# VectorE sums the squares of q and k before it multiplies them by the cosine table

## The chip, the cores and the metric

The kernel runs on one core of a Trainium2 chip. The metric is the device time in microseconds from the start to the end of one execution. Three runs of the kernel before gave 4605.73, 4609.78 and 4610.02 us, so the median is 4609.78 us.

The engines are named as in the profile: PE is TensorE (PEld its weight loads), DVE is VectorE, ACT is ScalarE, POOL is GpSimd and SP is SyncE. L754 is line 754 of the kernel before.

## The reference

`x` is 8 batches of 512 tokens with 128 channels, all in f32. A first causal attention with 16 heads of 8 channels and a layer norm come first. Then six layers follow, each of which is a local attention with 16 heads of 64 channels in windows of 32 tokens, and a gated feed-forward. A last residual sum and layer norm end the kernel. The part that the change touches is this one:

```python
q = l2norm(q) * qs;  k = l2norm(k) * ksc          # per head: t / max(norm(t), 1e-12)
q = q * cos * scale + rotate_half(q) * sin * scale
k = k * cos * inv   + rotate_half(k) * sin * inv
out = local_attention(q, k, v)
for i in range(6):
    x = attn_layer(shift_tokens(x), ...) + x
    x = ffn_layer(shift_tokens(x), ...) + x
```

The kernel multiplies by the tables first and by the reciprocal of the norm last, since the norm is one number per token and head.

## The kernel before

The six layers over eight batches are 48 iterations. Each iteration is cut into 8 units: two halves of the heads (8 heads each) times four tiles of 128 tokens. That makes 384 units, numbered `n`; `u = n % 8` is a unit's place in its iteration. Every engine runs its own program, written out by hand as `step(n)` for n = 0, 1, 2, ..., and the engines meet only through semaphores. An engine works its instructions off in order, so a waiting instruction holds up everything behind it on that engine. Step n works on several units at once: the projection of unit n, the scores of unit n-1, the softmax and the values of unit n-2, and the transposed output of unit n-3. The feed-forward of an earlier iteration is spread in small pieces over the steps by `ff(n, spot)`. Its pieces at v = 4 fall into the steps with u = 4, and so on; pieces at v = 8 to 10 fall into u = 0 to 2 of the iteration after.

In step n the engines do this around the change:

- PE projects q and k of unit n (L1067), turns the output `on` of unit n-3 (L1075, helper line L889), projects the values (L1083), runs a piece of feed-forward, and turns k and q of unit n-1, `qkr`, as soon as DVE has written it (`norm_done`, helper line L889). It then turns the softmax `pr` of unit n-2, runs another piece, computes the scores of unit n-1 (L1112, L1120) and the product with the values of unit n-2 (L1132), and runs a last piece. In the steps with u = 4 the piece after the values is L1192, the mean of the layer norm. It waits for `y_added`, the two residual sums of DVE (L815, L816).
- ACT computes the exponential of unit n-2 (L511), copies q and k of unit n out of PSUM into `raw` (L524, `raw_done`) and squares them from PSUM into `sq` (L527, `sq_done`). After that it copies the transposed tiles (L534, L546, L549, L554) and the values (L562).
- POOL multiplies `raw` by the sine table into `qs_` (L394, `sin_done`), then waits for `red_done`, clamps the sums of squares (L402) and takes the power -0.5 (L405, `rn_done`).
- DVE sums the exponentials (L730, L733), multiplies `raw` by the cosine table into `qc` (L747, `cos_done`), sums the squares (L754, `red_done`), adds the sine part to `qc` (L762, `add_done`), takes the maximum of the scores of unit n-1 and subtracts it (L770, L774, `sub_done`), divides the output of unit n-2 (L782, `o_done`), and multiplies `qc` by the reciprocal norm (L789, `norm_done`). The ff pieces are between these. In steps with u = 7 the sums of the exponentials come after L754.

Of the kernel before, what the change touches and what calls it, by code (L numbers as in the profile page):

```python
# [23 lines left out]
ALU = mybir.AluOpType  # L24
ACT = mybir.ActivationFunctionType
AX = mybir.AxisListType
# [77 lines left out]
def unit_of(n):  # L104
    it, u = divmod(n, UNITS)
    return it // B, it % B, it, u, u // NT, u % NT
# [8 lines left out]
def need(eng, sem, value):  # L115

    if isinstance(value, int) and value <= 0:
        return
    eng.wait_ge(sem, value)  # L119


def build(nc, x, wq1_d, wk1_d, wv1_d, wqkv_d, qs_d, ks_d, wo_d, lng_d, lnb_d, w1_d, b1_d, w2_d, b2_d,
          rot_d, masks_d, ident_d, parts_d, out):
    with ExitStack() as ctx:
        def sb(name, shape, dt=F32):
            return ctx.enter_context(nc.sbuf_tensor(name, shape, dt))

        def sem(name):
            return ctx.enter_context(nc.semaphore(name))
# [51 lines left out]
        sq, raw, qc, qs_ = (heads_qk[:, i * 2 * HH * D:(i + 1) * 2 * HH * D].rearrange("p (h d) -> p h d", d=D)  # L181
                              for i in range(4))
        kz = heads_qk[:].bitcast(F16).rearrange("p (g r t) -> p g r t", g=G1, r=GH)
        ss = sb("ss", [P, 2 * HH])
# [49 lines left out]
        proj_done, v_done, raw_done, sq_done, v_copied = sem("proj_done"), sem("v_done"), sem("raw_done"), sem("sq_done"), sem("v_copied")  # L234
        vwin_in = (sem("vwin_in_even"), sem("vwin_in_odd"))
        red_done, clamp_done, rn_done, cos_done, sin_done, add_done, norm_done, tab_done = (
            sem("red_done"), sem("clamp_done"), sem("rn_done"), sem("cos_done"), sem("sin_done"), sem("add_done"), sem("norm_done"),
            sem("tab_done"))
# [363 lines left out]
        def _(dve):  # L602
# [125 lines left out]
            def sums(m2):  # L728
                dve.wait_ge(exp_done, m2 + 1)
                nc.vector.tensor_reduce(lsum[:], pr[:], AX.X, ALU.add).then_inc(sum_done, 1)  # L730
                dve.wait_ge(sum_done, m2 + 1)
                need(dve, o_done, m2)
                nc.vector.reciprocal(rl[:], lsum[:]).then_inc(rl_done, 1)  # L733

            def step(n):
                l, b, it, u, hf, j = unit_of(n)
                m, m2 = n - 1, n - 2
                late = u == 7 and n >= 2 * UNITS - 1
                ff(n, 0)
                if 0 <= m2 < N and not late:  # L740
                    sums(m2)
                if n < N:

                    dve.wait_ge(raw_done, n + 1)
                    dve.wait_ge(tab_done, l + 1)
                    need(dve, norm_done, n)
                    nc.vector.tensor_tensor(qc.rearrange("p (a h) d -> p a h d", a=2),  # L747
                                            raw.rearrange("p (a h) d -> p a h d", a=2),
                                            tab[:, l % 2, 2 * j, :].rearrange("p (a o d) -> p a o d", a=2, o=1)
                                            .broadcast_to([P, 2, HH, D]),  # L750
                                            ALU.mult).then_inc(cos_done, 1)
                    dve.wait_ge(sq_done, n + 1)
                    need(dve, clamp_done, n)
                    nc.vector.tensor_reduce(ss[:], sq, AX.X, ALU.add).then_inc(red_done, 1)  # L754
                if 0 <= m2 < N and late:
                    sums(m2)
                ff(n, 1)
                if n < N:

                    dve.wait_ge(cos_done, n + 1)  # L760
                    dve.wait_ge(sin_done, n + 1)
                    nc.vector.tensor_tensor(qc.rearrange("p h (t f) -> p h t f", t=2),  # L762
                                            qc.rearrange("p h (t f) -> p h t f", t=2),
                                            qs_.rearrange("p h (t f) -> p h t f", t=2)[:, :, ::-1, :],
                                            ALU.add).then_inc(add_done, 1)
                ff(n, 2)
                if 0 <= m < N:

                    dve.wait_ge(s_done, m + 1)
                    nc.vector.tensor_reduce(mx[:], SB_.rearrange("p (h k) -> p h k", k=2 * WIN), AX.X,  # L770
                                            ALU.max).then_inc(max_done, 1)
                    dve.wait_ge(max_done, m + 1)
                    need(dve, exp_done, m)
                    nc.vector.tensor_tensor(sm[:], SB_.rearrange("p (h k) -> p h k", k=2 * WIN),  # L774
                                            mx[:].unsqueeze(2).broadcast_to([P, HH, 2 * WIN]),
                                            ALU.subtract).then_inc(sub_done, 1)
                if 0 <= m2 < N:

                    dve.wait_ge(pv_done, m2 + 1)
                    dve.wait_ge(rl_done, m2 + 1)  # L780
                    need(dve, ot_done, m2)
                    nc.vector.tensor_tensor(on[:], OB.rearrange("p (h d) -> p h d", d=D),  # L782
                                            rl[:].unsqueeze(2).broadcast_to([P, HH, D]), ALU.mult).then_inc(o_done, 1)
                if n < N:

                    dve.wait_ge(rn_done, n + 1)
                    dve.wait_ge(add_done, n + 1)
                    need(dve, qt_done, n)
                    nc.vector.tensor_tensor(qkr[:], qc, rn[:].unsqueeze(2).broadcast_to([P, 2 * HH, D]),  # L789
                                            ALU.mult).then_inc(norm_done, 1)  # L790
                ff(n, 3)
# [60 lines left out]
            for n in range(N + LAG):  # L852
                step(n)
# [413 lines left out]
```

## Time and profile before

| what | us |
| --- | --- |
| median of three runs | 4609.78 |
| the profiled execution | 4613.13 |
| its span, first to last instruction | 4611.3 |
| PE busy (89% of the span) | 4105.2 |
| DVE busy (85%) | 3919.5 |
| ACT busy (64%) | 2961.0 |
| POOL busy (58%) | 2696.8 |

The time of the profiled execution is the span plus what lies around it. Busy time is a mean over the whole kernel: the first attention takes the first part of the span, the 384 units run from about 590 us to about 4540 us, and the last norm comes at the end. An engine can be busy and yet be held up by another inside an instruction, because the duration of an instruction in the profile runs from its start to its end, with any stall in it.

### The profile page before, as it was taken

The page shows a single profiled execution, that of the slowest core. Times are in us where ns is not written, and L with a number is a line of the kernel's source. Part 1 is how long each engine was busy: PE and PEld are TensorE (multiplying, and loading weights), DVE is VectorE, ACT ScalarE, POOL GpSimd, SP SyncE. Part 2 cuts the span into 40 slices and gives each one's busy share as a digit, 9 for nine tenths or more (in the row PEclk, how much of TensorE's full clock was granted, in tenths as well). Part 3 has the DMA queues.
Part 4 walks back from the last instruction along what each step waited for, and adds up shares of the span by engine and source line. Part 5 has one row for each costly group of instructions (what it writes and reads, how often), then busy time and mean ns, then how long its engine had stood idle before and what let it go on. Part 6 is the DMA issues. An engine that isn't in the chain of part 4 may idle for free.

```text
span 4611.3 us, 108243 instructions
## 1 busy us (share of the span) xinstructions
PE 4105.2 (89%) x41611; PEld 2445.9 (53%) x41611; DVE 3919.5 (85%) x4816; ACT 2961.0 (64%) x4794; POOL 2696.8 (58%) x1239
## 2 busy tenths in 40 slices
PE   7888869999999999999999998999989999999995
PEld 3444445555555555555555555555555555555553
DVE  5566578999989888899898989989899898988985
ACT  4444456766667666676666667667676676766663
POOL 1000066666666666666666666676666666666662
PEclk9899989999999999999999999999999999999997
DMA  2000012222222222222222222222222222222221
GB/s 58 5 2 5 1 40 48 51 51 48 62 61 49 49 49 51 67 53 53 50 48 55 61 56 49 48 50 64 58 49 53 48 48 66 57 50 48 48 50 34
DMA packets 107722, 218.74 MB, mean 47 GB/s; under 512 B 34550, under 2 KB 51572, under 8 KB 107252
## 3 DMA queue, kind: packets, MB, share of 16 engines
q1 hardware_dynamic: 107252, 212.27, 19.8%
q8 instruction: 319, 5.23, 0.5%
q14 instruction: 151, 1.24, 0.1%
HBM read 21.33 MB, written 2.10 MB: 5 GB/s over the span
## 4 chain that ended last, share of the span: by engine, by line
POOL 52%; issue 47%; POOLq 1%; DVE 0%; PE 0%; ACT 0%; DVEq 0%; ACTq 0%
POOL heads_qk L394 23%; POOL rn L405 21%; POOL cl L402 7%; POOL frs L387 1%; POOLq L119 1%; PE banks L1067 0%; POOL stream L358 0%; POOL kT L359 0%; DVE y L675 0%; POOL tab L378 0%; DVE heads_qk L747 0%; POOL qv L365 0%; POOL oT L366 0%; POOL rs L422 0%; POOL rs L371 0%
## 5 line engine op out<-in xcount | busy, mean ns | idle before, releaser
L394 POOL TENSOR_TENSOR heads_qk<-heads_qk,tab 128x1024 f32<-128x1024 f32 x384 | 1103.3, 2873 | 341.6 <-ACT heads_qk L524 333.6
L405 POOL TENSOR_TENSOR rn<-cl,neghalf 128x16 f32<-128x16 f32 x384 | 1164.6, 3033 | 32.0
L747 DVE TENSOR_TENSOR heads_qk<-heads_qk,tab 128x1024 f32<-128x1024 f32 x384 | 801.3, 2087 | 42.0 <-ACT heads_qk L524 34.4
L402 POOL TENSOR_SCALAR cl<-ss 128x16 f32<-128x16 f32 x384 | 335.5, 874 | 793.9 <-DVE ss L754 793.9
L789 DVE TENSOR_TENSOR qkr<-heads_qk,rn 128x1024 f32<-128x1024 f32 x384 | 488.9, 1273 | 305.1 <-POOL rn L405 305.1
L1067 PE MATMUL banks<-wqkv,stream 128*128 128x512 f32 x1536 | 739.9, 604 | 1.7 <-ACT stream L465 1.3
L546 ACT ACTIVATE kT<-banks 64x512 f32<-64x512 f32 x768 | 454.7, 592 | 378.9 <-PE banks L889 369.4
L511 ACT ACTIVATE pr<-sm 128x512 f32<-128x512 f32 x384 | 241.8, 630 | 644.3 <-DVE sm L774 643.7
L524 ACT ACTIVATE heads_qk<-banks 128x1024 f32<-128x1024 f32 x384 | 393.7, 1025 | 220.9 <-PE banks L1067 213.4
L1120 PE MATMUL banks<-kT,qT 128*32 128x128 f32 x12288 | 418.0, 276 | 101.7 <-ACT qT L549 82.4
L889 PEld LDWEIGHTS banks<-ident,qkr 128*128 128x128 f32 x3072 | 371.9, 146 | 251.0 <-issue 174.3
L1120 PEld LDWEIGHTS banks<-kT,qT 128*32 128x32 f32 x12288 | 325.6, 110 | 330.2 <-ACT kT L546 325.9
L762 DVE TENSOR_TENSOR heads_qk<-heads_qk 128x1024 f32<-128x1024 f32 x384 | 463.9, 1208 | 2.4 <-POOL heads_qk L394 2.4
L754 DVE TENSOR_REDUCE ss<-heads_qk 128x16 f32<-128x1024 f32 x384 | 463.9, 1208 | 0.0
L562 ACT ACTIVATE p_vwin<-banks 64x512 f32<-64x512 f32 x768 | 451.7, 588 | 9.6
L889 PE MATMUL banks<-ident,qkr 128*128 128x128 f32 x3072 | 430.9, 283 | 29.6 <-DVE qkr L789 25.1
L1067 PEld LDWEIGHTS banks<-wqkv,stream 128*128 128x128 f32 x1536 | 280.7, 190 | 319.8 <-issue 318.0
L1147 PE MATMUL banks<-oT,wo 128*128 128x512 f32 x768 | 421.3, 631 | 1.7 <-DVE fh L798 1.1
L1083 PE MATMUL banks<-wqkv,stream 128*64 128x256 f32 x3072 | 417.0, 392 | 0.0
L1132 PE MATMUL banks<-qv,pT 128*32 128x128 f32 x6144 | 413.9, 273 | 0.0
L1132 PE MATMUL banks<-p_vwin,pT 128*32 128x128 f32 x6144 | 403.4, 273 | 0.0
L527 ACT ACTIVATE heads_qk<-banks 128x1024 f32<-128x1024 f32 x384 | 390.8, 1018 | 0.0
(135 smaller groups left out, 7144.2 us busy)
## 6 DMA issues: line engine op xcount, KB each, us to landing
qv<-p_vwin SPq DMA_DIRECT2D x1344, 128.0 KB, 2.4
qv<-p_vwin SPq DMA_DIRECT2D x192, 64.0 KB, 2.0
wqkv<-in_L_ffn_Wqkv_dram SPq DMA_DIRECT2D x12, 768.0 KB, 5.1
wo<-in_L_ffn_Wo_dram SPq DMA_DIRECT2D x6, 512.0 KB, 4.1
xin<-in_L_attn_x_dram SPq DMA_DIRECT2D x8, 256.0 KB, 2.8
w<-in_L_ffn_W_dram SPq DMA_DIRECT2D x6, 341.0 KB, 3.3
out_dram<-y SPq DMA_DIRECT2D x4, 256.0 KB, 2.3
out_dram<-xin SPq DMA_DIRECT2D x4, 256.0 KB, 2.3
```

The source lines that it names most:

```text
L394: pool.tensor_tensor(qs_.rearrange("p (a h) d -> p a h d", a=2), raw.rearrange("p (a h) d -> p a h d", a=2), tab[:, l % 2, 2 * j + 1, :].r ...
L402: pool.tensor_scalar(cl[:], ss[:], 1e-24, None, ALU.max).then_inc(clamp_done, 1)
L405: pool.tensor_tensor(rn[:], cl[:], neghalf[:], ALU.pow).then_inc(rn_done, 1)
L546: nc.scalar.activation(kT[rows, :, r, PAD + mj * P:PAD + (mj + 1) * P], KB[rows, :].rearrange("p (h t) -> p h t", t=P), ACT.Copy).then_inc ...
L747: nc.vector.tensor_tensor(qc.rearrange("p (a h) d -> p a h d", a=2), raw.rearrange("p (a h) d -> p a h d", a=2), tab[:, l % 2, 2 * j, :].r ...
L754: nc.vector.tensor_reduce(ss[:], sq, AX.X, ALU.add).then_inc(red_done, 1)
L762: nc.vector.tensor_tensor(qc.rearrange("p h (t f) -> p h t f", t=2), qc.rearrange("p h (t f) -> p h t f", t=2), qs_.rearrange("p h (t f) - ...
L789: nc.vector.tensor_tensor(qkr[:], qc, rn[:].unsqueeze(2).broadcast_to([P, 2 * HH, D]), ALU.mult).then_inc(norm_done, 1)
L889: return nc.tensor.transpose(dst, src, ident[:])
L1067: last = nc.tensor.matmul(QK[:, i, :], stream[:, batch(b, at, P)], wqkv[:, i * INNER + hf * 512:i * INNER + hf * 512 + 512], start=True, s ...
L1120: last = nc.tensor.matmul(SB_[32 * w:32 * w + 32, h * P:(h + 1) * P].rearrange("p (r k) -> p r k", r=2), qT[:, h, 32 * w:32 * w + 32], kT[ ...
L1132: last = nc.tensor.matmul(OB[32 * w:32 * w + 32, h * P:(h + 1) * P], pT[:, h, 32 * w:32 * w + 32], v[:, (2 * (m2 % NT) + w // 2) * HP + h] ...
```

## The change

In DVE's `step(n)` the sum of the squares L754, with its two waits, moves ahead of the product with the cosine table L747. Nothing is added or removed, and no other engine's program is touched.

```diff
@@ -741,6 +741,9 @@
                     sums(m2)
                 if n < N:
 
+                    dve.wait_ge(sq_done, n + 1)
+                    need(dve, clamp_done, n)
+                    nc.vector.tensor_reduce(ss[:], sq, AX.X, ALU.add).then_inc(red_done, 1)
                     dve.wait_ge(raw_done, n + 1)
                     dve.wait_ge(tab_done, l + 1)
                     need(dve, norm_done, n)
@@ -749,9 +752,6 @@
                                             tab[:, l % 2, 2 * j, :].rearrange("p (a o d) -> p a o d", a=2, o=1)
                                             .broadcast_to([P, 2, HH, D]),
                                             ALU.mult).then_inc(cos_done, 1)
-                    dve.wait_ge(sq_done, n + 1)
-                    need(dve, clamp_done, n)
-                    nc.vector.tensor_reduce(ss[:], sq, AX.X, ALU.add).then_inc(red_done, 1)
                 if 0 <= m2 < N and late:
                     sums(m2)
                 ff(n, 1)
```

## Rows read from the trace of the kernel before

**Rows 1.** The page: busy time of each engine, and shares of the chain of waits

```profile
PE 4105.2 (89%) x41611; PEld 2445.9 (53%) x41611; DVE 3919.5 (85%) x4816; ACT 2961.0 (64%) x4794; POOL 2696.8 (58%) x1239
POOL 52%; issue 47%; POOLq 1%; DVE 0%; PE 0%; ACT 0%; DVEq 0%; ACTq 0%
```

**Rows 2.** Busy time by stretch: u = 3, u = 4, u = 7, one iteration

```profile
core 0: us, PE busy (x) PEld busy (x) DVE busy (x) ACT busy (x) POOL busy (x), PEclk, DMA share, GB/s
1605.05:1614.96 9.91, 9.84 (x101) 5.71 (x100) 8.73 (x10) 6.39 (x10) 7.42 (x3) 1.00 0.24 55
1614.96:1626.92 11.96, 8.92 (x105) 5.84 (x103) 10.52 (x15) 7.04 (x12) 9.37 (x4) 1.00 0.13 29
1645.32:1657.16 11.84, 9.91 (x104) 5.80 (x101) 10.36 (x12) 10.27 (x15) 8.66 (x4) 1.00 0.22 51
1595.26:1676.45 81.19, 74.40 (x795) 45.12 (x791) 73.54 (x83) 55.96 (x86) 55.50 (x26) 1.00 0.22 50
```

**Rows 3.** Timeline of PE, u = 4 (start, us, instruction, [idle before <-releaser])

```profile
1620.54 1.12 PE L1192 MATMUL banks<-stream,mean_w 128*128 128x512 f32 x2 [2.11 <-DVE stream L816]
```

**Rows 4.** Timeline of DVE, from u = 3 into u = 4

```profile
1609.96 2.55 DVE L747 TENSOR_TENSOR heads_qk<-heads_qk,tab 128x1024 f32<-128x1024 f32 x1
1612.44 1.21 DVE L754 TENSOR_REDUCE ss<-heads_qk 128x16 f32<-128x1024 f32 x1
1613.57 1.21 DVE L762 TENSOR_TENSOR heads_qk<-heads_qk 128x1024 f32<-128x1024 f32 x1
1617.94 1.23 DVE L789 TENSOR_TENSOR qkr<-heads_qk,rn 128x1024 f32<-128x1024 f32 x1 [1.24 <-POOL rn L405]
1619.79 0.70 DVE L816 TENSOR_TENSOR stream<-banks,stream 64x512 f32<-64x512 f32 x1
```

**Rows 5.** Timeline of POOL, u = 3

```profile
1608.07 3.36 POOL L394 TENSOR_TENSOR heads_qk<-heads_qk,tab 128x1024 f32<-128x1024 f32 x1
1613.73 1.16 POOL L402 TENSOR_SCALAR cl<-ss 128x16 f32<-128x16 f32 x1 [2.30 <-DVE ss L754]
1614.97 2.93 POOL L405 TENSOR_TENSOR rn<-cl,neghalf 128x16 f32<-128x16 f32 x1
```

**Rows 6.** Timeline of DVE and POOL, u = 4 and u = 5

```profile
1624.34 1.22 DVE L762 TENSOR_TENSOR heads_qk<-heads_qk 128x1024 f32<-128x1024 f32 x1
1631.12 1.21 DVE L754 TENSOR_REDUCE ss<-heads_qk 128x16 f32<-128x1024 f32 x1
1633.88 1.21 DVE L762 TENSOR_TENSOR heads_qk<-heads_qk 128x1024 f32<-128x1024 f32 x1
...
1624.12 2.93 POOL L405 TENSOR_TENSOR rn<-cl,neghalf 128x16 f32<-128x16 f32 x1
1630.02 3.40 POOL L394 TENSOR_TENSOR heads_qk<-heads_qk,tab 128x1024 f32<-128x1024 f32 x1 [0.25 <-ACT heads_qk L524]
1633.38 0.69 POOL L402 TENSOR_SCALAR cl<-ss 128x16 f32<-128x16 f32 x1
1634.16 3.73 POOL L405 TENSOR_TENSOR rn<-cl,neghalf 128x16 f32<-128x16 f32 x1
```

**Rows 7.** Timeline of ACT, u = 4

```profile
1616.87 1.02 ACT L524 ACTIVATE heads_qk<-banks 128x1024 f32<-128x1024 f32 x1
```

**Rows 8.** Who waited for L816 and for L837 (us, times)

```profile
  PE banks L1192: 96.9, 48
...
  PE banks L1140: 23.7, 48
```

**Rows 9.** Busy time by stretch: the loop, and a u = 4 at lower clock

```profile
700.00:4500.00 3800.00, 3493.40 (x36720) 2125.43 (x36718) 3420.82 (x3876) 2592.04 (x3989) 2572.81 (x1166) 0.99 0.23 53
2515.54:2528.67 13.13, 10.61 (x105) 6.92 (x103) 10.84 (x15) 7.12 (x12) 9.52 (x4) 0.87 0.29 87
```

**Rows 10.** Timeline of POOL and DVE in the first iteration

```profile
635.52 2.35 POOL L394 TENSOR_TENSOR heads_qk<-heads_qk,tab 128x1024 f32<-128x1024 f32 x1
635.57 3.39 DVE L789 TENSOR_TENSOR qkr<-heads_qk,rn 128x1024 f32<-128x1024 f32 x1 [1.24 <-POOL rn L405]
```

## The prediction

> **What bounds the kernel now.** I read the page first. PE is busy for 89% of the span and DVE for 85%, yet the chain that ended last runs through neither: POOL has 52% of it, "issue" 47% [rows 1]. The chain shows how close POOL's work is to the loop, but not what a shorter POOL chain is worth. So next I cut one iteration of the loop at the starts of PE's projection (L1067) and read busy time by stretch. An iteration takes 81.19 us, with PE busy for 74.40. The 6.79 without PE are not spread evenly. In an ordinary unit (u = 3) PE is busy for 9.84 of 9.91 us; in u = 4 for 8.92 of 11.96; in u = 7 for 9.91 of 11.84 [rows 2]. In the ordinary units, then, PE is the bound, and a faster DVE changes little there. The reader is to see that the value of the change has to be looked for where PE waits for DVE.
>
> There are two such places in an iteration. In u = 4 PE sits idle for 2.11 us until the residual sum L816 has ended [rows 3]; over the kernel this wait is 96.9 us in 48 cases, a mean of 2.02. In u = 6 it waits for L837, 23.7 us in 48 cases, 0.49 each [rows 8]. The pause in u = 7 is ACT's (busy 10.27 of 11.84 us there, with two loads of its function table), and the change doesn't touch it.
>
> Now DVE and POOL around the moved instruction. L747 took 2.55 us in u = 3 [rows 4], against 1.21 to 1.23 for products of the same shape (L762, L789) [rows 4]. POOL's L394 ended at 1608.07 + 3.36 = 1611.43 and L747 at 1612.51, 1.08 later [rows 4, 5]. L747 stood still until POOL's product was through. It works the other way too: L394 itself took 3.36 beside L789, against 2.35 undisturbed [rows 5, 10], and the clamp L402 took 1.16 beside L762 [rows 4, 5]. Two operations of DVE and POOL that each read two large SBUF operands, or start while the other does, go one after the other. The reduction L754 isn't held: it took its usual 1.21 while L394 ran from 1630.02 to 1633.42 [rows 6]. So DVE now idles, inside L747, in a time in which L754 could run.
>
> **The change part by part.** No instruction is added or removed, no DMA or queue is passed, and the work of DVE is the same. What moves:
>
> 1. L754 comes under L394. Squares are ready one L527 after `raw`; L524 starts at 1616.87 and lasts 1.02, so `raw` is there at 1617.89 [rows 7], and a copy of the same shape later, about 1618.8, the squares. L394 needs 2.35 from `raw`, so L754 (1.13 from its start to the next) ends at `raw` + 2.1 and L747 then waits the last 0.3 us for POOL. L747 ends as before, and L762 starts right behind it instead of behind L754: 1613.57 - 1612.44 = 1.13 earlier [rows 4], less 0.11, because L762 now waits for the completion of the instruction directly ahead of it (no overlap of 0.08 and 0.03 between them). Gain at L762: 1.02 us. Where DVE is late already and L394 is over when it comes, L754 and L747 only swap: L762 loses 0.11.
>
> 2. The reciprocal norm. L402 now stands behind L747 and not behind L762. In u = 5 the clamp waited for one DVE product and slipped in ahead of L762: it took 0.69 and L762 kept its 1.21, and L405 then ended 3.73 after 1634.16, which is 2.80 after L762's end [rows 6]. In u = 3 L405 ended at 1617.90, 3.12 after L762's end at 1614.78 [rows 4, 5]. I take the order of u = 5 for all units, a gain of 0.3. The bounds are 0 (L402 finds no gap) and 0.3.
>
> 3. L789 is therefore 1.02 + 0.3 = 1.3 us earlier per unit. In u = 3 it waited 1.24 for L405 [rows 4]; that idle shrinks but stays, since L782 ends earlier as well. The gains add over neighbouring units, because an L789 that is over before `raw` no longer stretches POOL's L394 by 1.0 (3.36 against 2.35): u = 0 to 3 together bring L789 of u = 3 from 1617.94 to about 1615.6. Then L815 and L816 follow, and L816 ends at 1618.2 instead of 1620.49.
>
> 4. PE could start L1192 at 1620.54 - 2.11 = 1618.43 [rows 3]. L816 is there 0.2 earlier. So the whole wait goes, 2.02 on average. Next in the queue are the transposes of `qkr`, ready since 1616.8, and PE is the bound from there on.
>
> 5. In u = 6 L837 stands behind L789, whose forecast gain relative to PE (0.9 of idle before it in u = 5, from point 2) is more than 0.49, so this wait goes also. Here the gain could also be below nothing: L754 ahead of L747 in u = 5, where DVE arrives before the squares, costs 0.95 of waiting that only the hold by L394 repays. Bounds: -0.2 and 0.49. I take 0.49, which is nearest to u = 5 as measured.
>
> 6. The clock. After the pause in u = 4 the granted clock is at its lower level, 1.2 GHz, in some iterations: in the one at 2515.54 u = 4 took 13.13 us at a mean of 0.87, against 11.96 at 1.00 [rows 2, 9]. That is 1.17 per case. Over the loop the mean is 0.99 [rows 9], that is 1 to 3% of 3800 us below full level, some 20 stretches of 3.4 us. If all of them go, it is 23 us; if the pause of u = 7, which stays, draws them, nothing. I take half, 12.
>
> 7. The first iteration has no feed-forward on PE, so DVE and POOL set its pace, and each of its last 7 units gains 1.3 in place of nothing: 9 us. Bounds 0 and 14.
>
> Sum: 47 iterations (in the last, the pieces meet no unit) by 2.02 + 0.49 = 118, and 12, and 9, together 139 us. The profiled execution took 4613.13, so 4474; the median of the runs lies 3.35 below it, so **4471 us**, 3.0% faster. The other waits (transposes of `on` behind L782) I cost at nothing, for PE hides them: they are under 0.2 per unit.
>
> The Trainium skill has a rule that speaks against this ("SBUF — State Buffer", section "SBUF: two separate sides"): VectorE with two SBUF inputs and GpSimd take turns on a shared port pair, whoever starts first holds it for the whole instruction. For L394 and L747 the trace agrees. For L405 it doesn't: it ran from 1624.12 to 1627.05, and L762 beside it from 1624.34 took 1.22 [rows 6].
>
> **The rivals.**
>
> - *The gains don't add up (partial).* L789 of u = 3 gains only its own 1.3, as L402 misses the gap or u = 0 to 2 return theirs. Then 1.3 of the 2.02 goes and L837's wait half: 47 by 1.55 = 73, giving 4537. For it: in ordinary units PE is full [rows 2], so each unit starts anew from PE's time. Against it: it is just this that lets DVE run ahead.
>
> - *L394 overtakes L789 (slower).* POOL goes from L405 straight to the next unit's L394 if `raw` is ready. In the first iteration L394 started at 635.52 and L789 at 635.57 took 3.39, 2.16 too long [rows 10]. In the loop L789 started at 1617.94 and L394 only then [rows 4]; `raw` was there at 1617.89 [rows 7], a tie. If the new order tips it, the transposes of `qkr` are late by some 1.9. It decides from about 1.3 units per iteration on (2.5 / 1.9). With two: 47 by (3.8 - 2.5) = 61 slower, 4671. Against it: L405 ends earlier by 1.3 or more while `raw` hangs on PE, so the tie should tip to L789.
>
> - *L405 holds L762 (slower).* L402 and L405 now come up between L747 and L762. If L405 got in ahead and held DVE for its 2.93, L774 would be late by 3.2 - 1.0 = 2.2, and `raw` with it. In four ordinary units that is 8.8 - 2.5 = 6.3 by 47, or 296 slower: 4906. It is the rule just named applied to L405; the row speaks against it.
>
> - *No effect.* The loop is set by PE and ACT, and u = 4 finds another wait of 2 us (the statistics of the norm, through L822): 4610. Against it: L822's input is L1192 itself.
>
> **How the numbers follow.** Forecast 4471: 0.63, between 4430 (the 139, with 11 more from the clock, 5 from the first iteration, and 0.5 more per iteration from the waits costed at nothing, together 179) and 4510. Partial: 0.22. No effect: 0.06. L394 overtakes: 0.06. L405 holds: 0.03. The range reaches from 4430 to 4545, past the partial case. Below 0.2%, or 9 us, a measurement can't tell from no change: faster 0.85, same 0.06, slower 0.09.
>
> **What would show it.** L747 at most 1.6 us where it took 2.5 to 3.2; L754 never longer than 1.21; L402 near 0.25 or ending with L747, with L762 at 1.21; L789's idle below 1.1; PE's wait before L1192 under 0.3; u = 4 near 9.8 us at clock 1.00; ordinary units still 9.7 to 9.9. The prediction is wrong if PE's busy share in u = 4 doesn't rise, if L789 or L762 is drawn out, or if the ordinary units change by more than 0.3.

## The result, and the profile after

The changed kernel takes 4427.58 us (median of 4 runs, 4425.4 to 4427.7), the one before 4609.38 beside it. The ratio is 0.9606, with a 95% interval of 0.9589 to 0.9623. The change saves 182 us, 3.9%. The forecast was 4471 us with a range of 4430 to 4545. The sign and the mechanism were right. The time lies 2.4 us below the range, since a saving of 139 us was forecast.

The page of the kernel after, against [rows 1] (busy us, share of the span, instructions):

```profile
PE 4035.3 (91%) x41611; PEld 2422.6 (55%) x41611; DVE 3644.5 (82%) x4816; ACT 2961.2 (67%) x4794; POOL 2827.3 (64%) x1239
```

DVE issues the same 4816 instructions and is busy for 275 us less. In nearly all of those us the product with the cosine table had been running on paper and standing still in fact: its mean went from 2087 to 1393 ns, 267 us over the 384 units. POOL is busy for 131 us more, for a reason shown below.

The stretches of the kernel after, cut at the starts of L1067 as in [rows 2] (us, then busy us of PE, PEld, DVE, ACT and POOL, granted clock, DMA share, GB/s): u = 3, u = 4, u = 6 and one iteration.

```profile
1625.35:1635.03 9.68, 9.62 (x100) 5.79 (x99) 8.04 (x10) 6.63 (x11) 7.86 (x4) 1.00 0.25 57
1635.03:1644.87 9.84, 8.78 (x104) 5.92 (x103) 9.12 (x13) 6.77 (x12) 7.27 (x4) 1.00 0.15 35
1653.99:1662.72 8.73, 8.67 (x99) 5.31 (x97) 8.22 (x11) 6.83 (x11) 6.44 (x4) 1.00 0.25 55
1605.98:1684.22 78.24, 73.95 (x791) 45.37 (x790) 67.76 (x85) 55.91 (x86) 57.66 (x26) 1.00 0.23 52
```

The same stretch u = 6 in the kernel before, which [rows 2] doesn't have:

```profile
1636.04:1645.32 9.28, 8.72 (x98) 5.31 (x96) 8.35 (x10) 6.82 (x11) 5.72 (x4) 1.00 0.23 52
```

An iteration went from 81.19 to 78.24 us, and 2.12 of the 2.95 are in u = 4 (11.96 to 9.84). PE's own work in the iteration hardly changed (74.40 and 73.95); its pauses did.

DVE of the kernel after, from u = 3 into u = 4, against [rows 4]. L746 is now the sum of the squares and L750 the product with the cosine table:

```profile
1629.24 1.22 DVE L746 TENSOR_REDUCE ss<-heads_qk 128x16 f32<-128x1024 f32 x1 [0.51 <-ACT heads_qk L527]
1630.37 1.44 DVE L750 TENSOR_TENSOR heads_qk<-heads_qk,tab 128x1024 f32<-128x1024 f32 x1
1631.85 1.22 DVE L762 TENSOR_TENSOR heads_qk<-heads_qk 128x1024 f32<-128x1024 f32 x1
...
1635.89 1.23 DVE L789 TENSOR_TENSOR qkr<-heads_qk,rn 128x1024 f32<-128x1024 f32 x1 [0.55 <-POOL rn L405]
...
1637.74 0.70 DVE L816 TENSOR_TENSOR stream<-banks,stream 64x512 f32<-64x512 f32 x1
```

POOL of the kernel after in u = 3, against [rows 5]:

```profile
1628.37 2.36 POOL L394 TENSOR_TENSOR heads_qk<-heads_qk,tab 128x1024 f32<-128x1024 f32 x1 [1.73 <-ACT heads_qk L524]
1630.70 1.22 POOL L402 TENSOR_SCALAR cl<-ss 128x16 f32<-128x16 f32 x1
1632.01 3.85 POOL L405 TENSOR_TENSOR rn<-cl,neghalf 128x16 f32<-128x16 f32 x1
```

L394 runs from 1628.37 to 1630.73, and L746 inside that time at its usual 1.22. The cosine product waits 0.22 us for the rest of L394 and takes 1.44, where it took 2.55. L402 waits for that product and slips in ahead of L762, which keeps its 1.22. L405 then stands still beside L762 and ends at 1635.86, 2.79 after the end of L762 at 1633.07. Before, that was 3.12. The added busy time of POOL is mostly this: L402 and L405 now wait inside themselves, where POOL used to be idle. Over the kernel they are busy for 128 and 198 us more, while L394, which L789 now holds less often, is busy for 187 us less (its mean went from 2873 to 2386 ns).

Who waited for L816 and for L837 in the kernel after, against [rows 8] (us, times):

```profile
  PE banks L1192: 1.5, 1
...
  PE banks L1140: 0.8, 1
```

Both waits of PE for DVE, 96.9 and 23.7 us before, are gone.

For the whole loop I took the distance between the starts of L524 from unit to unit, and its mean over all iterations but the first. The last column counts the stretches of the granted clock at its lower level, from 700 us to the end of the loop.

| us, by unit | u = 0 | 1 | 2 | 3 | 4 | 5 | 6 | 7 | sum | stretches at the lower clock |
| --- | --- | --- | --- | --- | --- | --- | --- | --- | --- | --- |
| before | 9.80 | 9.66 | 9.85 | 9.85 | 12.49 | 9.04 | 9.39 | 11.86 | 81.93 | 22 |
| after | 9.69 | 9.65 | 9.83 | 9.68 | 9.92 | 9.04 | 8.83 | 11.72 | 78.36 | 0 |

The loop gives 47 x 3.57 = 168 us of the 187.7 between the two profiled executions (4613.13 and 4425.4). The first iteration, from the first L524 to the ninth, was 81.3 us and is 71.1, which gives 10. Another 7.5 lie ahead of the first L524 (at 594.78 and at 587.30), in the first attention, which the change doesn't touch, and 2 behind the last L524. The first 12 units, up to the first L1192, were 122.9 us and are 109.6; 3 of these 13 us belong to the second iteration and are in the 168 already.

### The profile page after: what moved, and what is told of

The parts are those of the page before. It is cut to its first block, busy times and chain, and to the rows that moved or that the text cites. A ratio compares the mean times of both kernels' runs of the same rounds, so it can differ in the third digit from the quotient of the medians.

```text
span 4423.6 us, 108244 instructions
## 1 busy us (share of the span) xinstructions
PE 4035.3 (91%) x41611; PEld 2422.6 (55%) x41611; DVE 3644.5 (82%) x4816; ACT 2961.2 (67%) x4794; POOL 2827.3 (64%) x1239
## 3 DMA queue, kind: packets, MB, share of 16 engines
q14 instruction: 151, 1.24, 0.1%
## 4 chain that ended last, share of the span: by engine, by line
issue 54%; POOL 44%; PE 1%; ACT 1%; DVE 0%; POOLq 0%; DVEq 0%; ACTq 0%
POOL heads_qk L394 19%; POOL rn L405 13%; POOL cl L402 10%; POOL frs L387 1%; PE banks L1067 0%; POOLq L119 0%; PE banks L1120 0%; ACT heads_qk L527 0%; PE banks L1132 0%; ACT kT L546 0%; POOL tab L378 0%; DVE heads_qk L750 0%; DVE heads_qk L762 0%; ACT qT L549 0%; PE banks L1192 0%
## 5 line engine op out<-in xcount | busy, mean ns | idle before, releaser
L394 POOL TENSOR_TENSOR heads_qk<-heads_qk,tab 128x1024 f32<-128x1024 f32 x384 | 916.1, 2386 | 801.6 <-ACT heads_qk L524 800.8
L405 POOL TENSOR_TENSOR rn<-cl,neghalf 128x16 f32<-128x16 f32 x384 | 1362.1, 3547 | 32.0
L1067 PE MATMUL banks<-wqkv,stream 128*128 128x512 f32 x1536 | 739.3, 604 | 1.6 <-ACT stream L465 1.3
L524 ACT ACTIVATE heads_qk<-banks 128x1024 f32<-128x1024 f32 x384 | 393.1, 1024 | 404.9 <-PE banks L1067 402.9
L746 DVE TENSOR_REDUCE ss<-heads_qk 128x16 f32<-128x1024 f32 x384 | 464.2, 1209 | 236.4 <-ACT heads_qk L527 234.0
L789 DVE TENSOR_TENSOR qkr<-heads_qk,rn 128x1024 f32<-128x1024 f32 x384 | 481.6, 1254 | 109.8 <-POOL rn L405 109.8
L750 DVE TENSOR_TENSOR heads_qk<-heads_qk,tab 128x1024 f32<-128x1024 f32 x384 | 534.8, 1393 | 0.0
L402 POOL TENSOR_SCALAR cl<-ss 128x16 f32<-128x16 f32 x384 | 463.5, 1207 | 33.5 <-DVE ss L746 33.4
L889 PEld LDWEIGHTS banks<-ident,qkr 128*128 128x128 f32 x3072 | 354.5, 141 | 226.4 <-issue 205.6
L762 DVE TENSOR_TENSOR heads_qk<-heads_qk 128x1024 f32<-128x1024 f32 x384 | 468.8, 1221 | 8.6 <-issue 0.2
L1067 PEld LDWEIGHTS banks<-wqkv,stream 128*128 128x128 f32 x1536 | 280.8, 191 | 319.7 <-issue 318.0
L889 PE MATMUL banks<-ident,qkr 128*128 128x128 f32 x3072 | 411.7, 275 | 17.7 <-DVE qkr L789 13.2
L480 ACT ACTIVATE p_vwin<-banks 128x256 f32<-128x256 f32 (+3 forms) x512 | 199.7, 439 | 288.7 <-PE banks L959 286.2
```

The source lines that it names most:

```text
L394: pool.tensor_tensor(qs_.rearrange("p (a h) d -> p a h d", a=2), raw.rearrange("p (a h) d -> p a h d", a=2), tab[:, l % 2, 2 * j + 1, :].r ...
L402: pool.tensor_scalar(cl[:], ss[:], 1e-24, None, ALU.max).then_inc(clamp_done, 1)
L405: pool.tensor_tensor(rn[:], cl[:], neghalf[:], ALU.pow).then_inc(rn_done, 1)
L889: return nc.tensor.transpose(dst, src, ident[:])
L1067: last = nc.tensor.matmul(QK[:, i, :], stream[:, batch(b, at, P)], wqkv[:, i * INNER + hf * 512:i * INNER + hf * 512 + 512], start=True, s ...
```

## The experiments

**Where in the iteration the gain is made.** Three kernels have L754 ahead of L747 in some of the units only, and a fourth in the first twelve units. The diff of the first against the kernel before; the others differ in the condition (`u == 3`, `u > 3`, `n < 12`).

```diff
+                    if u < 4:
+                        dve.wait_ge(sq_done, n + 1)
+                        need(dve, clamp_done, n)
+                        nc.vector.tensor_reduce(ss[:], sq, AX.X, ALU.add).then_inc(red_done, 1)
                     dve.wait_ge(raw_done, n + 1)
                     ...
-                    dve.wait_ge(sq_done, n + 1)
-                    need(dve, clamp_done, n)
-                    nc.vector.tensor_reduce(ss[:], sq, AX.X, ALU.add).then_inc(red_done, 1)
+                    if not (u < 4):
+                        dve.wait_ge(sq_done, n + 1)
+                        need(dve, clamp_done, n)
+                        nc.vector.tensor_reduce(ss[:], sq, AX.X, ALU.add).then_inc(red_done, 1)
```

> L754 ahead of L747 only in the units with u = 0 to 3. Theory (the gain is PE's wait before L1192 in u = 4, removed by what DVE gains over u = 0 to 3, and with it the falls of the clock there): the waits in u = 3 and u = 4 go, 47 by (2.12 + 0.23 + 0.05) = 113, the clock gives 26, the first units about 9: 148 less than before, about 4461 us, and PE waits under 0.3 us before L1192. The wait for L837 stays at about 0.5. Rival (the gain is spread over all units, half of them give half): about 4518 us.

Measured: 4488.23 us against 4604.76 before (ratio 0.9744, 0.9728 to 0.9761), 117 less where 148 were expected. By unit, u = 4 gained 2.47 and u = 3 0.17, near the 2.67 (with the clock) and 0.23 expected. PE's wait before L1192 went to 1.5 us, and no stretch at the lower clock was left in the loop. But u = 6 grew from 9.39 to 9.69. PE's wait for the norm's last step, the operation that is L837 in the kernel before (23.7 us there, [rows 8]), rose in this run, where L1140 is line 1145:

```profile
PE banks L1145: 38.3, 48
```

So PE, once it comes earlier out of u = 4, meets DVE late in u = 6. The theory holds for the place and was blind to this return, 0.30 us per iteration, which is 14 of the 31 us by which it missed.

> L754 ahead of L747 only in the units with u = 3. Theory (the gains of u = 0 to 3 add up, and the clock falls only after a pause of about 2 us): L789 of u = 3 is 1.3 to 1.4 earlier, so a pause of 0.7 us is left before L1192; 47 by 1.4 = 66, the clock gives 26 as the pause is short, 2 from the first units: about 4515 us. Rival 1 (the unit ahead of u = 4 does it alone): as with u = 0 to 3, about 4461 us. Rival 2 (the clock doesn't depend on this pause): about 4541 us, with some 20 stretches at the lower clock in the loop.

Measured: 4522.38 us (ratio 0.9810, 0.9793 to 0.9828), 82 less, where the theory expected 94, the first rival 148 and the second 69. The pause before L1192, which is L1197 in this run and the next, is 39.1 us in 43 cases, 0.8 per iteration. No stretch at the lower clock follows it; the only one left lies at 694 us, ahead of the first L1192:

```profile
PE banks L1197: 39.1, 43
```

u = 4 took 10.61 us, so it gained 1.88, of which 1.2 is the shorter wait. Both rivals fall: one unit doesn't do it alone, and the clock does hang on this pause.

> L754 ahead of L747 only in the units with u = 4 to 7. Theory: only the wait for L837 goes, 47 by 0.55 = 26, and about 5 in the first units, while PE's pause before L1192 stays at 2.0 us and the clock falls there as before: about 4579 us. Rival (the gain is spread over all units): about 4518 us.

Measured: 4523.34 us (ratio 0.9824, 0.9802 to 0.9847), 81 less where 31 were expected. The wait for L837 went, as forecast (u = 6 at 8.83). But u = 4 gained 0.78 as well. The wait before L1192 shrank to a mean of 1.7 us, and 10 stretches at the lower clock were left instead of 22:

```profile
PE banks L1197: 82.4, 48
```

The reading is that DVE comes out of u = 7 earlier and keeps a part of that through the four unchanged units up to u = 4; no run shows the carrying by itself. The number is near that of the rival, which spreads the gain over all units, but the table by unit is not: u = 1, 2 and 5 are within 0.05 of the kernel before. The halves give 117 and 81, together 198, more than the 182 of the whole, because both shorten the same pause (2.47 and 0.78 us in u = 4, 2.57 in the whole).

> L754 ahead of L747 only in the first 12 units, up to the first L1192. Theory (of the profiled difference of 22 us up to there, 15 come from the change and 7 from the clock in the first attention, which the change doesn't touch): 15 us less than before, about 4595 us. Rival 1 (the term of the prediction, 9 us): 4600 us. Rival 2 (all 22 are the change's): 4587 us.

Measured: 4593.91 us (ratio 0.9972, 0.9961 to 0.9984), 11 less against 4604.76. In its profile the 12 units from the first L524 took 108.6 us, against 122.9 before, but its first L524 started at 579.2. That start lay between 579 and 595 us in the 14 profiles of this study, with 41 to 99 us at the lower clock in its first 550 us and no edit there; the kernel before has both upper ends. In the medians 11 is between the prediction's 9 and the 15; the 22 is out. The two nearer ones can't be told apart by it, since the runs of this kernel spread from 4581.71 to 4598.93. The stretch in the profile (14.3) speaks for the larger. The two numbers don't mean the same stretch, though: the prediction's 9 us stood for the first iteration alone, and that took 70.0 us here, 11 less than before.

**What the hold is worth.** POOL's sine product is cut to one element per head, in the changed kernel and in the kernel before:

```diff
-                pool.tensor_tensor(qs_.rearrange("p (a h) d -> p a h d", a=2),
-                                   raw.rearrange("p (a h) d -> p a h d", a=2),
-                                   ...
+                pool.tensor_tensor(qs_[:, :, 0:1], raw[:, :, 0:1],
+                                   tab[:, l % 2, 2 * j + 1, 0:1].unsqueeze(1).broadcast_to([P, 2 * HH, 1]),
                                    ALU.mult).then_inc(sin_done, 1)
```

> The changed kernel with POOL's sine product L394 cut to one element per head, so that the rotation is left incomplete; the order of everything stays. Theory (in the loop PE and ACT set the time of the changed kernel, DVE and POOL have slack everywhere): at most 10 us faster than the changed kernel, 4418 to 4428 us, the gain lying in the first units, where PE has no feed-forward. Rival (POOL's product still binds each unit): several tenths of a us in every unit, under 4370 us.

> The kernel before with POOL's sine product L394 cut to one element per head (the rotation is left incomplete), L754 still behind L747. Theory (what the change won back is the time in which POOL's product holds L747): L747 takes 1.21 to 1.25 us without exception, the wait before L1192 goes, and the time is that of the changed kernel to 15 us, 4415 to 4443 us. Rival (the order of L754 itself counts, through POOL's earlier start): the wait before L1192 stays over 1 us and the time over 4520 us.

Measured: 4412.89 us with the new order and 4412.19 with the old one (ratios to before 0.9579, 0.9557 to 0.9601, and 0.9576, 0.9556 to 0.9596). The two agree unit by unit to 0.01 us. In the old order L747, which is line 745 in that run, is never held any more (min/median/max in ns):

```profile
L745 DVE TENSOR_TENSOR heads_qk<-heads_qk,tab x384: 1210/1224/1228, 592.9 to 4321.9; 128x1024 f32<-128x1024 f32 x192
```

Without POOL's product it makes no difference where L754 stands. What the change wins back is the time in which the product holds DVE. And the changed kernel is nearly at the floor that PE and ACT set with their programs in this order: its loop takes 78.36 us per iteration, this one 78.16 without POOL's large product. (The last experiment below changes the order on PE and goes under this floor.) The changed kernel was 12 us slower by the ratios to the kernel before, 15 in the medians, where at most 10 were expected; 9 lie in the loop and 3 in the first iteration.

**POOL's place behind L747.** The prediction took a small gain of 0.3 us per unit from L402 slipping in ahead of L762. Here it may not:

```diff
                 pool.wait_ge(red_done, n + 1)
+                pool.wait_ge(add_done, n + 1)
                 need(pool, rn_done, n)
```

> The changed kernel, with POOL's clamp L402 also waiting until L762 has ended, as it mostly did before the change. Theory (what counts is that L762 is earlier; the earlier start of POOL's chain is a small term): L789 of u = 3 is 0.5 later, L1192 waits 0.3 to 0.4 more: 47 by 0.35 = 16 slower than the changed kernel, about 4444 us. Rival (what counts is that POOL gets its sums earlier): at least a third of the gain returns, over 4485 us.

Measured: 4782.6 us (ratio 1.0381, 1.0364 to 1.0399), slower than the kernel before by 179 and than the changed one by 355. The theory (4444 us) missed it; the rival (over 4485 us) holds as a bound alone. The unit table says where: u = 6 takes 14.64 us in place of 8.83, u = 4 10.94, u = 5 9.61. The timelines of POOL and DVE there:

```profile
1676.98 2.34 POOL L394 TENSOR_TENSOR heads_qk<-heads_qk,tab 128x1024 f32<-128x1024 f32 x1
...
1677.05 3.35 DVE L790 TENSOR_TENSOR qkr<-heads_qk,rn 128x1024 f32<-128x1024 f32 x1 [1.52 <-POOL rn L406]
```

and that of PE:

```profile
1681.11 1.50 PE L1141 MATMUL banks<-fxn,w 128*128 128x512 f32 x2 [3.86 <-DVE fxn L838]
```

L790 is L789 of the other kernels, L838 is L837. This is the second rival of the prediction, and [rows 10] in the loop: POOL ends the reciprocal norm, `raw` of the next unit is there already, and its product starts 0.07 us ahead of L789 and holds it for 2.1 us. PE then pauses for 3.86, and the clock falls, once in each of the 47 iterations after the first. POOL waits longer here than in the kernel before: L789 comes 3.45 us after the end of L762, where it came after 3.16 ([rows 4]) and now comes after 2.82. So the run doesn't measure the 0.3 us; it shows what lies 0.6 us beyond them.

> The changed kernel with L402 waiting for L762 to end (as in the run before, 4783 us), and with POOL's product L394 of a unit also waiting for L789 of the unit ahead. Theory (that run was slow because L394 got ahead of L789 and held it for 2.1 us, with L837 and PE's clock behind it): L789 takes 1.23 throughout, u = 6 falls from 14.6 to under 9.9 us, about 4540 us. Rival (the later reciprocal norm itself costs the time): 4780 us or more, as POOL now waits longer still.

The edit, on top of the last one:

```diff
                 need(pool, add_done, n)
+                need(pool, norm_done, n)
                 pool.tensor_tensor(qs_.rearrange("p (a h) d -> p a h d", a=2),
```

Measured: 4632.0 us (ratio 1.0054, 1.0037 to 1.0070), 151 us faster with one wait more. L789 has a mean of 1252 ns again, against 1523 in the run before, and u = 6 fell from 14.64 to 11.02. The overtaking thus cost 3.3 us per iteration, net of what the guard's own wait costs. The rival is out, but so are the 4540 us: 4.2 us per iteration against the changed kernel stay, in u = 4 (11.22), u = 5 (9.59) and u = 6 (11.02). They belong to the two waits of POOL together, the clamp's and the guard's, and this run doesn't part them.

**The clock.** The kernel before, with products of PE that nobody reads in front of the wait of L1192, to fill the pause:

```diff
-                        pe.wait_ge(y_added, 2 * f + 2)
                         need(pe, ff_added, 2 * f)
                         if bb == 0:
                             pe.wait_ge(be_done, 4 * l + 4)
+                        for _ in range(4):
+                            nc.tensor.matmul(F1, mean_w[:], x1[:, 0:NT, :].rearrange("p t c -> p (t c)"), start=True, stop=True)
+                        pe.wait_ge(y_added, 2 * f + 2)
```

> The kernel before, with four 128x512 products of PE that nobody reads put ahead of the wait of L1192; they write the bank that L1192 overwrites and take 1.7 us of the 2.1 that PE waits there. Theory (the pause makes the clock fall in some 22 iterations, at 1.17 us each): no stretch at the lower clock in the loop, 26 us less than before, 4583 us, though PE has more to do and L1192 starts as late as before. Rival (the falls don't come from the pause): no change, 4609 us, and the stretches stay.

Measured: 4648.62 us (ratio 1.0093, 1.0076 to 1.0110), 45 slower. The expectation took the time of a product wrongly: each is two passes (the profile counts L1192 twice per iteration), so four take 3.4 us and not 1.7, and L1192 came 1.3 us later. Only one stretch at the lower clock was left, at 689 us, ahead of the first L1192. The next run has `range(2)`:

> The kernel before, with two 128x512 products of PE that nobody reads ahead of the wait of L1192 (four took 3.4 us and put L1192 back by 1.3; two take 1.7 of the 2.0 us of waiting). Theory (the pause makes the clock fall): no stretch at the lower clock in the loop, L1192 as late after L816 as before, u = 4 at 11.95 us instead of 12.49: 47 by 0.55 = 26 less than before, about 4579 us. Rival (the falls have another cause): 4604 us, and some 20 stretches.

Measured: 4580.64 us against 4611.03 (ratio 0.9945, 0.9925 to 0.9965). u = 4 took 11.96 us, the one stretch at the lower clock (at 690 us) again lay ahead of the first L1192, and no product of L1192 took over 697 ns. PE still waited for L816. The loop from 700 to 4300 us of the kernel before, which may be put beside [rows 9]:

```profile
700.00:4300.00 3600.00, 3309.28 (x34814) 2013.40 (x34813) 3242.39 (x3671) 2457.24 (x3781) 2436.88 (x1105) 0.99 0.23 53
```

and the same stretch in this run:

```profile
700.00:4300.00 3600.00, 3381.14 (x35202) 2034.31 (x35201) 3260.10 (x3694) 2473.89 (x3806) 2453.96 (x1112) 1.00 0.23 54
```

A kernel with more work on PE is 30 us faster in the medians, of which 22 are in the loop (47 by 81.93 - 81.46). The pause costs more than its length.

**The changed kernel again, and a version that beats both.** In u = 4 of the changed kernel PE has 0.93 us left in which it waits for ACT to copy the transposes. The mean of the norm goes behind these transposes (the diff is against the changed kernel):

```diff
                     last.then_inc(qt_done, 1)
+                ff(n, 3)
                 if 0 <= m2 < N:
                 ...
-                    if v == 3:
+                    if v == 3 and spot < 3:
                         out(f, 5 + spot)
-                    if (v, spot) == (4, 0):
+                    if (v, spot) == (4, 3):
                         pe.wait_ge(y_added, 2 * f + 2)
```

> The changed kernel again, beside the others of this job: 4427 us, within 8, and no stretch at the lower clock in the loop. It is the base for the version with the later mean and for the guarded one.

> The changed kernel, with PE's mean of the layer norm L1192 behind the transposes of qkr in u = 4 instead of ahead of them. There PE pauses 0.93 us for ACT's copies of these transposes; begun 0.9 us earlier, they are ready 0.8 us earlier, and the mean fills the time. Theory (PE's queue is the bound in u = 4 of the changed kernel): u = 4 falls from 9.84 to 9.1 us, 47 by 0.77 = 36 less, about 4391 us, faster than both kernels. Rival (DVE or the squares L578 of the norm bind there as well): less than 15 us, over 4412 us.

Measured: 4428.23 us for the changed kernel (ratio 0.9612, 0.9594 to 0.9630) and 4396.48 for this one (0.9539, 0.9518 to 0.9560), 32 us less. PE in u = 4 of the changed kernel:

```profile
1638.50 1.13 PE L1192 MATMUL banks<-stream,mean_w 128*128 128x512 f32 x2
1639.46 1.04 PE L889 MATMUL banks<-ident,qkr 128*128 128x128 f32 x8
...
1642.07 1.08 PE L1120 MATMUL banks<-kT,qT 128*32 128x128 f32 x32 [0.93 <-ACT qT L549]
```

and of the version with the later mean:

```profile
1632.88 1.37 PE L889 MATMUL banks<-ident,qkr 128*128 128x128 f32 x8
1634.08 1.02 PE L1193 MATMUL banks<-stream,mean_w 128*128 128x512 f32 x2
...
1635.81 1.08 PE L1121 MATMUL banks<-kT,qT 128*32 128x128 f32 x32
```

The pause before the scores is gone, and u = 4 takes 9.08 us instead of 9.92. u = 6 gave back 0.21 (9.04 instead of 8.83). 47 x (78.36 - 77.77) = 28 us of the 32 are in the loop.

## Why the prediction was right or wrong

- *What bounds the kernel.* Right. PE's share in u = 4 rose from 8.92 of 11.96 to 8.78 of 9.84, and the ordinary units moved by 0.17 at most. PE and ACT, in the order of their programs, were the floor, which the two runs without POOL's product show.
- *Step 1, L754 comes under L394.* Right, with its sizes: L747 from 2.55 to 1.44, L754 at 1.22, L762 at once behind it. The two runs without POOL's product show that the hold is the whole of it.
- *Step 2, the reciprocal norm.* Right in size: 2.79 us after L762's end, where 2.80 was taken from u = 5. The rule of the Trainium skill ("SBUF — State Buffer", section "SBUF: two separate sides"), by which L405 could have held L762 throughout, didn't come true: L762 never took more than 1.24 us. What the step had wrong is its weight. It was entered as 0.3 us with a lower bound of nothing, but it also sets which of L789 and L394 comes first, and a run with POOL 0.6 us later is slower than the kernel before.
- *Steps 3 and 4, the gains add up and the wait before L1192 goes.* Right: L816 ended at 1638.44, and PE's wait went from 96.9 to 1.5 us. Changing u = 3 alone took only 1.2 of the 2.0 us. The partial rival (4537) is out.
- *Step 5, L837.* Right: 23.7 to 0.8 us, u = 6 shorter by 0.56.
- *Step 6, the clock.* Mis-sized, 12 us for what measured 26 us: the 22 units u = 4 with a fall took 13.21 us on average and the ordinary ones without it 12.04, so 22 by 1.17. The run with two filler products shows it by itself, as 47 by the 0.53 between 12.49 and 11.96 in u = 4, which is 25. The prediction halved the term out of a doubt whether the pause in u = 7 would draw the falls; it drew none in 47 iterations.
- *Step 7, the first iteration.* 9 us for 10 in the profile (81.3 and 71.1). The even 1.3 us per unit was luck in the sum: by unit the gains go from 0 to 3.6 us. In the kernel before, L394 got ahead of L789 in four units of this iteration ([rows 10] is one of them), in the changed kernel only in the first.
- *The waits costed at nothing.* This step failed most. The prediction said that the transposes of `on` behind L782 lose under 0.2 us per unit and entered zero. In the table the units outside u = 4 and 6 gained 0.11, 0.01, 0.02, 0.17, 0 and 0.14. Each is under 0.2, as it said, but together they are 0.45, which is 21 us over the loop. In u = 3, with 8 of the 21 us, the transposes of `on` started 1.88 us after L1067 before and 1.72 after. In u = 7 and 0 the loss was only in the second iteration of each of the first five layers, where u = 7 took 12.98 us in place of 11.73 and the u = 0 behind it 10.10 in place of 9.69 (8 us), and in the very first u = 0 of the loop (3 us). The prediction had looked at one iteration inside a layer and hadn't seen it. In those five places POOL makes the tables of the next layer (L378), and it starts this product 0.06 us ahead of L789. The kernel before in the tenth iteration:

```profile
1401.73 2.36 POOL L378 TENSOR_TENSOR tab<-rot,qks 128x1024 f32<-128x1024 f32 x1
1401.79 3.37 DVE L789 TENSOR_TENSOR qkr<-heads_qk,rn 128x1024 f32<-128x1024 f32 x1 [1.24 <-POOL rn L405]
1405.22 1.09 PE L889 MATMUL banks<-ident,qkr 128*128 128x128 f32 x8 [1.57 <-DVE qkr L789]
```

This is the mechanism of the second rival, five times in both kernels. In the changed one L378 still holds L789 (3.38 us), but L789 comes earlier against PE, which waits 0.80 us for it in place of 1.57, and a wait of 1.26 for the next `on` is gone.
- *The sum.* 118 + 12 + 9 = 139 us, against 168 + 10 = 178 in the parts that the change touches. Of the difference of 39 the waits at nothing make up 21, the clock 14, step 5 some 3 and step 7 some 1. The profiled executions differ by 187.7, of which 7.5 are the first attention's doing; the medians differ by 182.
- *The range.* Its lower end had 11 us for the clock, 5 for the first iteration and 0.5 us per iteration for the waits at nothing, 179 in sum. The clock and the waits at nothing came true whole or nearly so (14 and 21 us for margins of 11 and 24), so the end of the range was close to the true sum and not a bound on it.
- *L394 overtakes L789.* In the loop of the changed kernel it didn't happen, as forecast, since L405 ends well ahead of `raw`. Its price was put at 1.9 us per unit; where it was made to happen, in one unit per iteration, it cost 3.3 net of the guard's wait, and PE's clock fell with it.

## What to carry to other kernels

A long duration of a cheap instruction can be a wait for another engine inside it. Compare it with the same shape elsewhere, see what ends just ahead of it, and put something in the gap that isn't held. Read what it is worth at the places where the bounding engine waits, and over many iterations, with the odd ones among them (here the second of each layer, where another engine has a table to make). Add up the small waits before calling them nothing: here each was under 0.2 us per unit, and together they made an eighth of the gain in the loop. And look at the clock: the pause of 2 us on PE cost half a us more on average, because the clock fell behind it in nearly half of the iterations.

## What the runs showed of the hardware

- VectorE products with two SBUF operands and GpSimd's go one after the other, but VectorE's reduction isn't held (1.22 us under L394), and GpSimd's power of 16 elements, 2.93 us long, is held by a product of VectorE at its start and holds none itself: L762 never took more than 1.24 us in either kernel.
- Where both engines are released at the same moment, 0.05 to 0.07 us decide who runs first, and the loser waits 2.1 us (L394 and L378 against L789).
- In the kernel before, the granted clock went to 1.2 GHz for 3.4 us after 22 of the 41 pauses of 2.11 us before L1192, and after none of the 6 of 1.47 us. After the pause of 1.85 us in u = 7 it never did, though with u = 4 to 7 changed it did after 6 of the 35 pauses of 1.73 to 1.76 us in u = 4; the length of the pause is not all that counts. After pauses of 0.9 us (u = 3 alone changed) it never fell, and with a pause of 3.9 us in every one of the 47 iterations.
- The first attention, the same in all kernels here, took 579 to 595 us, with 41 to 99 us at the lower clock in its first 550 us. That is a spread of up to 16 us between executions that has nothing to do with an edit.
